# VectorE's large SBUF additions in another instruction, and a dense layer split over two attention phases

### Which function is being tuned?

```python
x = _layernorm(x + hypergraph_conv(x, edges, ...))      # two convolutions with a batch norm between
x = _layernorm(x + gat(x, edges + self loops, ...))      # two attention layers, 4 heads of 64, then 1 of 128
x = _layernorm(x + gnn(x, src[:9375], dst[:9375], ...))  # third layer, after a layer norm of its own
x = _layernorm(x + schnet(x, edge_attr, src, dst, ...))  # fourth layer

# inside an attention layer, n nodes, self loops appended to the edges
h = (x @ W).reshape(n, heads, out_c)
e = leaky_relu(alpha_s[src] + alpha_d[dst], 0.2)
ex = exp(e - segment_max(e, dst)[dst])
alpha = ex / segment_sum(ex, dst)[dst]
out = segment_sum(alpha[:, :, None] * h[src], dst)
```

### What does the change do?

It has two parts. First, in every phase, `tensor_tensor` on 512 elements a partition whose two inputs both lie in SBUF becomes `scalar_tensor_tensor` with a multiplication by 1.0 ahead of the same operation: 17 places. `tensor_tensor` with an input in PSUM, and that of the sort, stay. Second, `Dense2` takes a range of node groups: groups 0 to 71 run in `att1`, groups 72 to 97 in `att2`. The loops of VectorE and ScalarE in these two phases go over rounds of eight edge groups, with 12 (`att1`) or 4 (`att2`) dense groups shared out among them, and the steps for edges stand eight groups ahead. TensorE's and SyncE's dense loops are plain ones. `att2` uses two PSUM banks for its lines where it had three.

```diff
-            dve.tensor_tensor(self.same[:, s], self.krow[:, s].rearrange("p (u e) -> p u e", u=U),
+            dve.scalar_tensor_tensor(self.same[:, s], self.krow[:, s].rearrange("p (u e) -> p u e", u=U), 1.0,
                               self.S.colf[:, key, bass.ds(q * U, U)].unsqueeze(2).to_broadcast([P, U, P]),
-                              ALU.is_equal).then_inc(self.matched, 1)
+                              ALU.mult, ALU.is_equal).then_inc(self.matched, 1)
...
+def side_by_side(eng, last, steps, per, last_b, steps_b, per_b):
+
+    lead = max([-(-n // per) for n, _ in steps] + [0])
+    lead_b = max([-(-n // per_b) for n, _ in steps_b] + [0])
+
+    def at(r):
+        taken = 0
+        for j in range(per):
+            for n, step in steps:
+                g = r * per + j + n
+                if 0 <= g < last:
+                    step(g // SLOTS, g % SLOTS)
+            while taken < (j + 1) * per_b // per:
+                for n, step in steps_b:
+                    g = r * per_b + taken + n
+                    if 0 <= g < last_b:
+                        step(g // SLOTS, g % SLOTS)
+                taken += 1
+
+    for r in range(-max(lead, lead_b), 0):
+        at(r)
+    whole = min((last - max([n for n, _ in steps] + [0])) // per, (last_b - max([n for n, _ in steps_b] + [0])) // per_b)
+    with eng.Fori(0, whole) as i:
...
+    for r in range(whole, max(-(-last // per), -(-last_b // per_b))):
+        at(r)
...
 class Dense2:
-    def __init__(self, f, T, S, out):
-        self.T, self.S, self.out = T, S, out
+    def __init__(self, f, T, S, out, first, groups, per, per_b):
+        part = slice(first * U * P, (first + groups) * U * P)
+        self.X2, self.X3, self.out, self.S = T["X2"][part, :], T["X3"][part, :], out[part, :], S
+        self.groups, self.per, self.per_b = groups, per, per_b
...
-            dve.tensor_tensor(self.xb[:, s], self.x[:, s], bc_rows(S.betac[:]), ALU.add).then_inc(self.xb_ready, 1)
+            dve.scalar_tensor_tensor(self.xb[:, s], self.x[:, s], 1.0, bc_rows(S.betac[:]), ALU.mult, ALU.add).then_inc(self.xb_ready, 1)
...
-            dve.tensor_tensor(self.x3[:, s], self.z[:, s], self.norm_2.of(s), ALU.mult).then_inc(self.x3_ready, 1)
+            dve.scalar_tensor_tensor(self.x3[:, s], self.z[:, s], 1.0, self.norm_2.of(s), ALU.mult, ALU.mult).then_inc(self.x3_ready, 1)
...
-            dve.tensor_tensor(self.o[:, s], self.w[:, s], self.norm_3.of(s), ALU.mult).then_inc(self.o_ready, 1)
+            dve.scalar_tensor_tensor(self.o[:, s], self.w[:, s], 1.0, self.norm_3.of(s), ALU.mult, ALU.mult).then_inc(self.o_ready, 1)
...
-        turns = 3
+        turns = 2 if whole else 3
...
-            pipelined(dve, iters, [(0, take_terms)], norm.vector_steps(dve) if norm else ())
+            side_by_side(dve, iters, [(8, take_terms)], norm.per, norm.groups, norm.vector_steps(dve), norm.per_b)
...
-            if norm:
-                pipelined(pe, iters, [], norm.tensor_steps(pe))
+            pipelined(pe, norm.groups, norm.tensor_steps(pe))
...
-            pipelined(act, iters, [(0, keep)], norm.scalar_steps(act) if norm else ())
+            side_by_side(act, iters, [(8, keep)], norm.per, norm.groups, norm.scalar_steps(act), norm.per_b)
...
-                        norm=lambda f: Dense2(f, T, S, out))
+                        norm=lambda f: Dense2(f, T, S, out, 0, 72, 8, 12))
...
-        attention_phase(nc, T, A, S, "att2", 1, T["H2"], (T["HS"], T["HD"]), whole=True)
+        attention_phase(nc, T, A, S, "att2", 1, T["H2"], (T["HS"], T["HD"]),
+                        norm=lambda f: Dense2(f, T, S, out, 72, 26, 8, 4), whole=True)
```

More of the change, by code:

```diff
@@ L670, in pipelined @@
         at(q)
+def side_by_side(eng, last, steps, per, last_b, steps_b, per_b):
[18 more added lines that the diff above has]
+    with eng.Fori(0, whole) as i:
+        taken = 0
+        for j in range(per):
+            for n, step in steps:
+                step(i * (per // SLOTS) + (j + n) // SLOTS, (j + n) % SLOTS)
+            while taken < (j + 1) * per_b // per:
+                for n, step in steps_b:
+                    step(i * (per_b // SLOTS) + (taken + n) // SLOTS, (taken + n) % SLOTS)
+                taken += 1
+    for r in range(whole, max(-(-last // per), -(-last_b // per_b))):
+        at(r)
 def in_pairs(last, *steps):
@@ L1081, in divide @@
                 r.out_free(dve, i, s)
-                m = dve.tensor_tensor(mean[:, s], rows[:, s, :, 0:C], inv[:, s].to_broadcast([P, U, C]),
-                                      ALU.mult)
+                m = dve.scalar_tensor_tensor(mean[:, s], rows[:, s, :, 0:C], 1.0, inv[:, s].to_broadcast([P, U, C]),
+                                      ALU.mult, ALU.mult)
                 m.then_inc(r.used, 1)
@@ L1086, in divide @@
                     dve.wait_ge(r.used, done(q))
-                    dve.tensor_tensor(mean[:, s], mean[:, s], bc_rows(S.affine[:, 0, :]), ALU.mult
+                    dve.scalar_tensor_tensor(mean[:, s], mean[:, s], 1.0, bc_rows(S.affine[:, 0, :]), ALU.mult, ALU.mult
                                       ).then_inc(scaled, 1)
                     dve.wait_ge(scaled, done(q))
-                    dve.tensor_tensor(mean[:, s], mean[:, s], bc_rows(S.affine[:, 1, :]), ALU.add
+                    dve.scalar_tensor_tensor(mean[:, s], mean[:, s], 1.0, bc_rows(S.affine[:, 1, :]), ALU.mult, ALU.add
                                       ).then_inc(shifted, 1)
@@ L1199, in divide @@
                 dve.wait_ge(turned, free(q))
-                dve.tensor_tensor(mean[:, s], rows[:, s, :, 0:C], safe[:, s].to_broadcast([P, U, C]),
-                                  ALU.mult).then_inc(r.used, 1)
+                dve.scalar_tensor_tensor(mean[:, s], rows[:, s, :, 0:C], 1.0, safe[:, s].to_broadcast([P, U, C]),
+                                  ALU.mult, ALU.mult).then_inc(r.used, 1)
             def take_product(i, s):
@@ L1220, in take_product @@
                     dve.wait_ge(flag_set, done(q))
-                    dve.tensor_tensor(z[:, s], z[:, s], bc_rows(bias[:]), ALU.add).then_inc(ln.z_ready, 1)
+                    dve.scalar_tensor_tensor(z[:, s], z[:, s], 1.0, bc_rows(bias[:]), ALU.mult, ALU.add).then_inc(ln.z_ready, 1)
             def statistics(i, s):
@@ L1406, in add @@
             r.wait_loads(dve, i, s, len(bufs))
-            dve.tensor_tensor(z[:, s], bufs[0][:, s, :, 0:C], bc_rows(self.bias), ALU.add
+            dve.scalar_tensor_tensor(z[:, s], bufs[0][:, s, :, 0:C], 1.0, bc_rows(self.bias), ALU.mult, ALU.add
                               ).then_inc(self.added if len(bufs) == 2 else ln.z_ready, 1)
@@ L1785, in add_own @@
                 dve.wait_ge(x_done, free(q))
-                dve.tensor_tensor(z[:, s], res[:, s, :, 0:C], rows[:, s, :, 0:C], ALU.add).then_inc(z_ready, 1)
+                dve.scalar_tensor_tensor(z[:, s], res[:, s, :, 0:C], 1.0, rows[:, s, :, 0:C], ALU.mult, ALU.add).then_inc(z_ready, 1)
             def normalize(i, s):
@@ L1791, in normalize @@
                 dve.wait_ge(x_stored[s], (i + 1) * 16)
-                dve.tensor_tensor(x2[:, s], z[:, s], scale.of(s), ALU.mult).then_inc(x_done, 1)
+                dve.scalar_tensor_tensor(x2[:, s], z[:, s], 1.0, scale.of(s), ALU.mult, ALU.mult).then_inc(x_done, 1)
             pipelined(dve, NODE_GROUPS, [
@@ L1833, in load @@
             sp.wait_ge(self.turned, free(q))
-            sp.dma_start(self.x[:, s], groups_of(self.T["X2"])[q]).then_inc(self.loaded[s], 16)
+            sp.dma_start(self.x[:, s], groups_of(self.X2)[q]).then_inc(self.loaded[s], 16)
         def store_x3(i, s):
@@ L1838, in store_x3 @@
             sp.wait_ge(self.x3_ready, done(q))
-            sp.dma_start(groups_of(self.T["X3"])[q], self.x3[:, s]).then_inc(self.x3_stored[s], 16)
+            sp.dma_start(groups_of(self.X3)[q], self.x3[:, s]).then_inc(self.x3_stored[s], 16)
         def store_o(i, s):
@@ L1848, in finish @@
         for s in range(SLOTS):
-            sp.wait_ge(self.x3_stored[s], 16 * (stores_of(NODE_GROUPS, s) + 1))
-            sp.wait_ge(self.o_stored[s], 16 * (stores_of(NODE_GROUPS, s) + 1))
+            sp.wait_ge(self.x3_stored[s], 16 * (stores_of(self.groups, s) + 1))
+            sp.wait_ge(self.o_stored[s], 16 * (stores_of(self.groups, s) + 1))
     def tensor_steps(self, pe):
@@ L2098, in _, with attention_phase @@
             ])
-def attention_phase(nc, T, A, S, name, H, table, kept, norm=None, whole=False):
+def attention_phase(nc, T, A, S, name, H, table, kept, norm, whole=False):
     ET, HT = EDGE_TILES, HALF_T
@@ L2145, in attention_phase @@
         primed = prime_stores(f, stored, ways, S.ident_dram)
-        norm = norm(f) if norm else None
+        norm = norm(f)
         block = f.block()
@@ L2373, in _ @@
             sp.dma_start(edge_keys[:, 1, :], T["last"][0:1, 0:ET].to_broadcast([HT, ET])).then_inc(loaded, 16)
-            if norm:
-                norm.sync_start(sp)
```

(14 more changed lines are left out.)

### What did one profiled run look like?

The page is one execution under the profiler, slowest core; times in us unless marked ns, Lnnn a source line. Parts: engine busy times, 40 slices in busy tenths (PEclk is TensorE's granted clock), DMA queues, the critical chain, the costliest instruction groups (busy, mean ns, idle before and its releaser), DMA issues. The chain is left out here.

```text
span 6450.4 us, 77214 instructions
## 1 busy us (share of the span) xinstructions
PE 3278.6 (51%) x14028; PEld 2412.9 (37%) x14028; DVE 3347.6 (52%) x9118; ACT 2385.9 (37%) x7813; POOL 4134.0 (64%) x4005
## 2 busy tenths in 40 slices
PE   1145713474366133335997656397630244665665
PEld 0134402342344122224775444386630123443332
DVE  7454414442147013335996877676940575554544
ACT  0044313321123012223776888333420254654443
POOL 0175745476757566777732877475777377777777
PEclk9999999986555555557998777698865556776876
DMA  0496459833643794223777777597654594333432
GB/s 12 105 251 162 111 106 191 168 89 95 154 107 100 114 133 90 72 71 110 221 221 184 232 228 222 155 299 218 174 123 108 158 279 130 117 108 114 132 110 85
DMA packets 1414679, 944.74 MB, mean 146 GB/s; under 512 B 169250, under 2 KB 1306846, under 8 KB 1414418
## 3 DMA queue, kind: packets, MB, share of 16 engines
q1 hardware_dynamic: 999346, 568.73, 32.8%
q0 software_dynamic: 130384, 219.36, 15.6%
q10 hardware_dynamic: 284816, 155.37, 8.1%
HBM read 536.67 MB, written 457.15 MB: 154 GB/s over the span
## 5 line engine op out<-in xcount | busy, mean ns | idle before, releaser
L124 POOL DMA_INDIRECT att_got<-X1A,coli x392 | 465.2, 1187 | 327.7 <-DMA att_spare<-in_ident 193.9
L124 POOL DMA_INDIRECT n_sum_v<-EW,coli x392 | 388.1, 990 | 319.0 <-issue 112.2
L534 PE MATMUL n_sum_acc<-n_sum_v,n_sum_same 128*128 128x129 f32 x784 | 197.9, 433 | 600.8 <-DMA n_sum_v<-EW,coli 292.4
L124 POOL DMA_INDIRECT e_sum_v<-in_x,coli x196 | 196.5, 1002 | 349.9 <-SPq L485 290.5
L534 PEld LDWEIGHTS n_sum_acc<-n_sum_v,n_sum_same 128*128 128x128 f32 x784 | 171.8, 323 | 626.9 <-issue 468.6
L1866 PE MATMUL att_d_ps_z<-Wzg,att_d_x_t 128*128 128x256 f32 x784 | 289.6, 534 | 213.4 <-DVE att_d_z L1909 110.3
L534 PE MATMUL e_sum_acc<-e_sum_v,e_sum_same 128*128 128x129 f32 x784 | 199.8, 438 | 354.6 <-issue 144.2
L534 PEld LDWEIGHTS e_sum_acc<-e_sum_v,e_sum_same 128*128 128x128 f32 x784 | 175.0, 329 | 380.7 <-issue 356.7
L1866 PEld LDWEIGHTS att_d_ps_z<-Wzg,att_d_x_t 128*128 128x128 f32 x784 | 200.2, 268 | 276.3 <-DVE att_d_z L1909 105.1
L124 POOL DMA_INDIRECT coli<-in_src_list,coli x196 | 245.1, 1250 | 67.9 <-issue 62.6
L124 POOL DMA_INDIRECT gat1sum_kept<-F,coli x196 | 204.4, 1043 | 124.6 <-POOLq L88 65.2
(11 more groups left out here) (463 smaller groups left out, 11606.2 us busy)
## 6 DMA issues: line engine op xcount, KB each, us to landing
X1A<-dense_rows SPq DMA_DIRECT2D x98, 272.0 KB
H<-dense_res SPq DMA_DIRECT2D x98, 264.0 KB
RAW<-gat1sum_sums ACTq DMA_DIRECT2D x49, 520.0 KB
gat1rows_rows<-RAW SPq DMA_DIRECT2D x49, 520.0 KB
RAW<-e_sum_sums ACTq DMA_DIRECT2D x98, 258.0 KB
RAW<-n_sum_sums ACTq DMA_DIRECT2D x98, 258.0 KB
e_sum_krow<-keys SPq DMA_DIRECT2D x98, 256.0 KB
n_sum_krow<-keys SPq DMA_DIRECT2D x98, 256.0 KB
```

The costliest lines, as they stand in the source:

```text
L124: return pool.indirect_dma_start(out, None, table, bass.IndirectOffsetOnAxis(ap=index, axis=0))
L534: m = pe.matmul(self.acc[s % 2][:, u, 0:self.w], self.same[:, s, u, :], self.v[:, s, u, :], start=True, stop=True)
```

### What were the times without the change?

| | us |
|---|---|
| kernel, median of 3 | 6457.54 |
| profiled execution, its own time | 6452.17 |
| its span | 6450.4 |
| POOL busy | 4134.0 (64%) |
| DVE (VectorE) busy | 3347.6 (52%) |
| PE (TensorE) busy | 3278.6 (51%) |
| ACT (ScalarE) busy | 2385.9 (37%) |
| gathers of `att1`, first start to last start | 3479.5 to 4077.7 |
| gathers of `att2`, first start to last start | 4785.5 to 5029.1 |

### What happened to the run time?

The kernel needs nearly the same time, 0.45% more.

The kernel became slower: 6483.97 us (median of 6, 6477.42 to 6493.73) against 6452.42 us for the kernel before (median of 6 in the same comparison, 6442.76 to 6468.08). The ratio is 1.0045, with a 95% interval of 1.0035 to 1.0056. The profiled execution after has a span of 6492.0 us.

What follows compares the result with a forecast made beforehand. POOL's gathers were taken to set the first attention phase's pace. Net 60 us saved there, 18 us added in the second and 40 us saved elsewhere gave about 82 us saved: 6375 us, 8 times in 10 between 6325 and 6425.

Steps and rivals of the forecast that it cites:

- The plain operation holds POOL off: First attention phase: a gather starting under two back-to-back TENSOR_TENSORs of SBUF operands takes 1.95 us instead of 0.94.
- The new one does not: First attention phase: a gather starting with SCALAR_TENSOR_TENSORs keeps its 0.94 us, so the new instruction should not hold POOL off.
- First phase, 110 us less of gathers: First attention phase: 392 gathers at about 1.25 us make 488 us where they took 599, about 110 us less.
- With 98 dense groups VectorE would be the limit: First attention phase: with faster gathers, VectorE would limit at 98 dense groups; with 72 it about keeps up.
- Tails of dense work behind the last gathers: About ten dense steps left after the first attention phase's last gather, near 50 us; about four after the second's, 18 us.
- Second phase: Second attention phase: 26 dense groups run under its 245 us of gathers, with 18 us added behind them.
- Elsewhere, 40 us given back in POOL-bound loops: Other POOL-bound loops: gin's gathers at 1044 ns and the sums' at 990 exceed 945 by some 60 us, 40 given back.
- The stated way to the other side: DMA engines about 0.78 busy keep gathers at 1.53 us spacing, tails come on top: 6525 us; slower by over 0.3%: 0.05.

### Why was the prediction wrong?

The kernel was predicted to become faster, 6375 us with a range of 6325 to 6425, and became slower by 0.45%, to 6484 us. The main cause is that the split moved dense work beside the second attention phase's gathers and left dense work behind the last gather of both, and the gathers did not speed up enough to pay for it, because SCALAR_TENSOR_TENSOR with two SBUF operands holds POOL's gathers off exactly as TENSOR_TENSOR does. With the instruction exchanged alone the ratio was 0.9999, with gathers of 1184 ns against 1187; with the split alone it was 1.005.

Point by point:

- "The plain operation holds POOL off": right. Of 97 us by which the first phase's 392 gathers exceeded 0.94 us each, 93 us fell on gathers that began under 512-element SBUF instructions.
- "The new one does not": this is the step that failed. It was read from a single place, a gather of 0.94 us that began with four 128-element instructions whose scalar is read from SBUF. That these hold POOL little is true (0.05 us on average over 58 gathers), but it is not due to the opcode, as the exchange alone shows. The same opcode at 512 elements, in `o = w*rstd` of the dense layers, held gathers by 0.94 us on average, in the same place where the old one had held them by 0.96. Two runs that cut the three dense instructions in four, with the scalar in the instruction and with it read from SBUF, made it worse (ratios 1.0087 and 1.0192), so the resemblance to the harmless instructions was the wrong thing to go by altogether.
- First phase, 110 us less of gathers: 59.4 us. POOL busy fell by 44.5 us (465.2 to 420.7) as 72 dense groups replaced 98, and a wait of 16.5 us on a store went away. All of this is due to the split: with the instruction exchanged alone the gathers took 599.9 us, and with the split alone 540.2.
- "With 98 dense groups VectorE would be the limit", the reason for the split: no run shows it. VectorE was busy for 439.4 of the first phase's 598 us in the kernel before, less than the 488 us to which the gathers were to fall.
- Tails of dense work behind the last gathers, forecast 50 and 18 us: right, 45.6 and 17.1 us. With the edges' steps no longer eight groups ahead they were gone, but POOL then waited 14.6 and 34.7 us at the two starts; net the ratio was 1.0026 instead of 1.0045.
- Second phase: the dense groups were to run under 245 us of gathers at no cost. The gathers took 276.4 us. POOL's busy time rose by 21.6 us (185.1 to 206.7), held by 26 groups' SBUF instructions, and its idle time between them by 11.2 us (70.3 to 81.5), of which waits for stores of gathered rows are 9.0 (4.6 to 13.6). The 21.6 us follow from the same wrong step. What lengthened the idle time is not shown; the dense work of ScalarE, which also issues those stores, runs in this phase too.
- Elsewhere, 40 us given back in POOL-bound loops: none is shown. With the exchange alone the kernel kept its time (0.9989 to 1.0008). One of the terms, the third layer's gathers at 1044 ns, was held most by VectorE's scans (10.2 of 20.5 us of delay in the kernel before), which the change does not touch. Another, the sums' gathers at 990 ns, belongs to a loop that also waited 103.6 us for TensorE and 103.2 us for a queue of SyncE, so POOL did not set its pace alone.
- The stated way to the other side was DMA engines too busy to let gathers come faster. That was not it: they were 0.70 busy in the first phase after, less than the 0.77 before, and POOL's idle time between gathers was still 0.30 us.

The sum with what was measured: -59.4 + 45.6 + 32.8 + 17.1 = +36.1 us for the two phases, where the forecast had -60 + 18 for them and -40 elsewhere. That both tails came out nearly as forecast shows that the schedule was read rightly; the terms that failed, the gathers' speed in both phases and the 40 us, rest on the opcode, but for the 11.2 us of idle time in the second phase.

### What carries over to other kernels?

In this kernel, indirect DMAs issued by GpSimd lose time to VectorE instructions with both inputs in SBUF, whichever of the two opcodes does the work. Instructions with an operand in PSUM cost nothing (0.00 us), another opcode changed nothing, and cutting the work in short back-to-back instructions made it worse. Work moved beside a stream of gathers that had been undisturbed cost that stream 21.6 us, although the engine that does the work had time. And steps that ran ahead in a shared loop were paid back as a tail or, without the lead, as a wait at the start: price both before choosing.

A difference between two instructions seen at one place in a trace should be checked over all of them, sorted by what else differs (length, operands, neighbours), before it carries a forecast.

### What else the runs showed of the hardware

A hold can last longer than one instruction. The dense layers' VectorE work has a row of instructions with both tensors in SBUF, back to back: `x3 = z*rstd`, `w = z*rstd+c` (four of 128 elements), `o = w*rstd` and, mostly, `xb = x+beta`. A gather that starts 0.15 us into the 0.68 us `o` was delayed by 1.01 us, through it and `xb`, in both kernels; with the same work in eight short instructions by up to 1.43 us in the first phase, and with slower short ones (the scalar from SBUF, 344 ns each instead of 284) by up to 2.17 us from there, and by 2.69 us from further back. In other places of the same loop POOL got in at the next boundary: under `w`, four instructions 0.26 us apart, the delay never passed 0.19 us in the kernel before and after.

This is regular. Take the gathers that met one of these instructions with another right behind it. Those that met `x3` or `w` were let in by the end of the very instruction they met, 101 of 101 in the kernel before and 92 of 92 in the kernel after. Those that met `o` were held over the next instruction, to the end of the row, in 78 of 78 cases before and 68 of 69 after; with the opcode alone exchanged it was 78 of 79. This is where nearly all of the delay comes from. The rule is not the place alone: with the scalar of the 512-element instructions read from SBUF, 20 of 66 that met `o` were let in at its end, and with short instructions of that kind 14 of 34 that met `w` were held. What sets it is not known.

The Trainium skill, "SBUF — State Buffer", section "SBUF: two separate sides", has the port pair locked for one whole instruction; here the rows show 1.01 us against an instruction of 0.68 us, so by the measurement a hold can span several in a row.

The same page's section "Who interferes with whom" infers that `tensor_tensor` takes only the read interface while writing descriptors needs the write interface, so that it would not stall DMAs issued by GpSimd. The indirect DMAs of this kernel were held by 1.01 us, so for them the measurement decides against it. They also read a column of row numbers from SBUF, and no run shows which of their accesses was held.

The granted TensorE clock differed between executions, also where the code is the same. Two runs on one chip, the kernel with the dense layers' instructions cut in four (first line) and the one with the edges' steps not ahead (second line), over 300 to 450 us from the start; columns are the window, its length, busy time and count of PE, PEld, DVE, ACT and POOL, then granted clock, DMA share and GB/s:

```profile
300.00:450.00 150.00, 60.42 (x234) 52.00 (x233) 87.02 (x359) 72.40 (x179) 114.35 (x118) 1.00 0.94 257
```

```profile
300.00:450.00 150.00, 60.44 (x234) 51.98 (x233) 87.13 (x358) 72.92 (x180) 114.35 (x118) 0.50 0.93 259
```

One had 2.4 GHz granted and the other 1.2 GHz, doing the same work in the same time; their first attention phases began at 3451.4 and 3452.9 us. The kernel after had the lower clock too (0.675 of full speed on average against 0.754), and that does not explain its longer time: with the instruction exchanged alone, one and the same kernel took 6416.9 to 6421.8 us in three executions at 0.751 to 0.757 and 6412.1 to 6429.8 us in seven at 0.675 to 0.680.
